# Spread searches, a shift row made through DRAM, and a turn by transposes

**Trace summary.** The page is one execution under the profiler, slowest core; times in us unless marked ns, Lnnn a source line. Parts: engine busy times, 40 slices in busy tenths (PEclk is TensorE's granted clock), DMA queues, the critical chain, the costliest instruction groups (busy, mean ns, idle before and its releaser), DMA issues.

```text
span 3720.8 us, 60161 instructions
## 1 busy us (share of the span) xinstructions
PE 3496.1 (94%) x15304; PEld 2079.9 (56%) x15304; DVE 2235.9 (60%) x3567; ACT 1815.4 (49%) x3073; POOL 2285.8 (61%) x1732
## 2 busy tenths in 40 slices
PE   6999999999999989999899999999999999999974
PEld 5555565556555565555655556555565556555542
DVE  6666366654666556664666646666466665666543
ACT  4444454445545555454554445454455545544531
POOL 2666556664666737777466665776556665666732
PEclk9999999999999999999999999999999999999986
DMA  4000120002222242222422223222232224122278
GB/s 136 11 13 8 45 69 21 20 16 91 83 71 74 69 134 64 70 70 69 128 77 76 76 73 104 77 76 73 93 106 75 76 63 121 50 77 71 66 233 266
DMA packets 215667, 296.93 MB, mean 80 GB/s; under 512 B 79537, under 2 KB 80049, under 8 KB 215473
## 3 DMA queue, kind: packets, MB, share of 16 engines
q1 hardware_dynamic: 215472, 294.70, 26.6%
HBM read 185.60 MB, written 83.89 MB: 72 GB/s over the span
## 4 chain that ended last, share of the span: by engine, by line
PE 79%; DVE 9%; issue 6%; ACT 2%; DMA 2%; POOL 1%; DVEq 0%; ACTq 0%; SPq 0%; POOLq 0%
PE sum_bank L1061 25%; PE max_bank L874 12%; PE score_bank L939 11%; PE score_bank L941 10%; DVE tile_max L712 6%; PE score_bank L904 4%; PE side_bank L904 3%; PE side_bank L992 3%; ACT probs L576 1%; PE side_bank L1007 1%; PE side_bank L952 1%; PE side_bank L892 1%; PE side_bank L954 1%; PE side_bank L1009 1%; DVE cqueries L778 1%
## 5 line engine op out<-in xcount | busy, mean ns | idle before, releaser
L463 POOL TENSOR_TENSOR pool_total<-pool_total,probs 128x512 f32<-128x512 f32 x1408 | 1808.1, 1284 | 737.9 <-ACT probs L576 660.6
L712 DVE TENSOR_REDUCE tile_max<-max_bank 128x1 f32<-128x512 f32 (+1 forms) x1920 | 1295.7, 689 | 869.9 <-PE max_bank L874 837.2
L576 ACT ACTIVATE probs<-score_bank 128x512 f32<-128x512 f32 x2048 | 1203.6, 599 | 1074.1 <-PE score_bank L941 1038.9
L1061 PE MATMUL sum_bank<-probs,values 128*64 128x512 f32 x4096 | 935.4, 598 | 0.0
L939 PE MATMUL score_bank<-queries,keys_high 128*128 (+1 forms) x2048 | 859.8, 420 | 43.7 <-ACT probs L576 30.8
L874 PE MATMUL max_bank<-keys_high,search_q 128*128 128x512 f32 x1792 | 815.7, 456 | 17.2 <-DVE tile_max L712 1.6
L941 PE MATMUL score_bank<-queries_shift,keys_low 128*128 128x512 f32 x2048 | 815.6, 398 | 0.0
L1061 PEld LDWEIGHTS sum_bank<-probs,values 128*64 128x64 f32 x4096 | 271.2, 136 | 531.4 <-issue 473.0
L874 PEld LDWEIGHTS max_bank<-keys_high,search_q 128*128 128x128 f32 x1792 | 338.9, 189 | 359.2 <-DVE tile_max L712 160.0
L939 PEld LDWEIGHTS score_bank<-queries,keys_high 128*128 128x128 f32 x2048 | 390.6, 191 | 225.2 <-ACT probs L576 114.1
L941 PEld LDWEIGHTS score_bank<-queries_shift,keys_low 128*128 128x128 f32 x2048 | 390.3, 191 | 71.7 <-issue 3.3
(11 more groups left out here) (158 smaller groups left out, 3206.6 us busy)
## 6 DMA issues: line engine op xcount, KB each, us to landing
x_in<-in_x SPq DMA_DIRECT2D x64, 1024.0 KB, 5.7
resid<-in_x SPq DMA_DIRECT2D x56, 1024.0 KB, 5.5
out<-resid SPq DMA_DIRECT2D x56, 1024.0 KB, 4.4
search_q<-queries SPq DMA_DIRECT2D x64, 256.0 KB, 3.0
lat_in<-lat_scratch SPq DMA_DIRECT2D x120, 128.0 KB, 3.1
mix_in<-lat_scratch SPq DMA_DIRECT2D x112, 128.0 KB, 3.2
mix_in<-clat_scratch SPq DMA_DIRECT2D x112, 128.0 KB, 3.3
queries_shift<-queries SPq DMA_DIRECT2D x64, 128.0 KB, 4.4
```

The lines of the kernel that those rows point to most:

```text
L463: nc.gpsimd.tensor_tensor(pool_total[:, :], pool_total[:, :], probs[:, t % NE, :], ALU.add)\
L576: nc.scalar.activation(probs[:, t % NE, :], score_bank[t % 2][:, :], ACT.Exp).then_inc(probs_ready, 1)
L712: nc.vector.reduce_max(out, searched[:, :], AX.X).then_inc(max_taken, 1)
L1061: mm(sum_bank[half, :], values[:, u, :], probs[:, u % NE, :], start=u < 2, stop=u >= KEYTILES - 2).then_inc(probs_used, 1)
```

**Old kernel.**

| what | before |
|---|---|
| the profiled execution: time / span | 3722.62 us / 3720.8 us |
| mean granted clock of TensorE | 0.975 |
| busy: TensorE / its weight loads | 94% / 56% |
| busy: VectorE / ScalarE / GpSimd | 60% / 49% / 61% |
| chain of waits: TensorE / VectorE / issue / ScalarE / DMA | 79% / 9% / 6% / 2% / 2% |
| chain, line 1061 (values) / 874 (searches) | 25% / 12% |
| chain, VectorE line 712 (maximum of a search) | 6% |
| line 1061: instructions, busy | 4096, 935.4 us |
| line 712: instructions, mean | 1920, 689 ns |
| TensorE's wait for the probabilities (line 939 on line 576) | 30.8 us, 71 times |
| TensorE's wait for the row maximum (line 882 on line 716) | 28.9 us, 8 times |

**Computes.**

```python
def casual_attention(q, k, v):
    score = jnp.einsum('bcn,bcm->bnm', q, k)
    score = jax.nn.softmax(score, axis=-1)
    return jnp.einsum('bnm,bcm->bnc', score, v)
th = conv1x1(feature_map, w_theta).reshape(B, L, HW)
ph = conv1x1(feature_map, w_phi).reshape(B, L, HW)
g = conv1x1(feature_map, w_g).reshape(B, L, HW)
lat = casual_attention(th, ph, g).reshape(B, L, H, W)
sa_out = gamma_sa * conv1x1(lat, w_o) + feature_map
enc = conv1x1(sa_out, w_theta).reshape(B, L, HW)
phi_c = concepts.T[None]
lat2 = casual_attention(enc, phi_c, phi_c).reshape(B, L, H, W)
out = gamma_moca * conv1x1(lat2, w_o) + sa_out
```

**Patch.** The 32 searches of a block are no longer packed into the first 26 steps of the block before. Ten are done in the last ten steps of the block two before, one each, and 22 in the first 22 steps of the block before, one each; the first block of a batch does all 32 for the next block in its first 22 steps. The maximum is negated on VectorE, stored to DRAM and loaded back as a row by single elements (4 bytes), in place of four matmuls on TensorE and a copy on ScalarE. The two halves of the values' bank are added by VectorE (`fold_sums`) where a matmul with a folded identity did that; the block's result is then turned in step 5, by four transposes of 65 rows and four transposes of the 128 x 512 sums of probabilities, which VectorE then adds up along the free axis. The diff, cut to its core:

```diff
-SHIFT_STEP = 27
-SEARCHED = [min(SEARCHES, -(-(t + 1) * SEARCHES // 26)) for t in range(KEYTILES)]
+EARLY = 10
+def search_plan(first, late):
+    plan = [[] for _ in range(KEYTILES)]
+    due = KEYTILES - EARLY
+    for t in range(due):
+        lo, hi = (t * SEARCHES // due, (t + 1) * SEARCHES // due) if first else (t + EARLY, t + EARLY + 1)
+        plan[t] = [(1, i) for i in range(lo, hi)]
+    if not late:
+        for t in range(due, KEYTILES):
+            plan[t] = [(2, t - due)]
+    return plan
...
                 attend(b, 0, 0, side, first=True)
-                with loop(0, (BLOCKS - 2) // 2) as pair:
+                with loop(0, (BLOCKS - 4) // 2) as pair:
                     attend(b, 2 * pair + 1, 1, side)
                     attend(b, 2 * pair + 2, 0, side)
+                with loop((BLOCKS - 4) // 2, (BLOCKS - 2) // 2) as pair:
+                    attend(b, 2 * pair + 1, 1, side)
+                    attend(b, 2 * pair + 2, 0, side, late=True)
                 attend(b, BLOCKS - 1, 1, side, last=True)
...
+            def load_shift_row(b, j):
+                done = counted(b * (BLOCKS - 1) + j)
+                sp.wait_ge(top_ready, done)
+                sp.dma_start(shift_store[j % 2, :, :], raw(neg_max[:, :])).then_inc(shift_stored, 16)
+                sp.wait_ge(shift_stored, counted(16 * done))
+                row = raw(queries_shift[64:65, j % 2, :]).rearrange("a (s p) -> a s p", s=SUBS)
+                sp.dma_start(row, shift_load[j % 2:j % 2 + 1, :, :], allow_slow_non_contiguous=True)\
+                  .then_inc(row_loaded[j % 2], 16)
...
             def attend(b, j, side):
+                if j < BLOCKS - 2:
+                    load_next(b, j)
...
                 if j < BLOCKS - 1:
                     load_side(b, j + 1, side)
-                if j < BLOCKS - 2:
-                    load_next(b, j)
+                if j < BLOCKS - 1:
+                    load_shift_row(b, j + 1)
...
-                nc.scalar.activation(sums_t[:, :], sum_bank[:, :], ACT.Copy).then_inc(sums_copied, 1)
+                nc.scalar.activation(sums_t[0:LATENT, :], sum_bank[LATENT:PART, :], ACT.Copy).then_inc(sums_copied, 1)
...
                     exp_scores(b, j, t)
-                    if t == SHIFT_STEP + LEAD - 1 and not last:
-                        copy_shift(b, j + 1, 1 - parity)
...
+            def negate_max(b, j):
+                done = b * (BLOCKS - 1) + j
+                dve.wait_ge(row_max_ready, b * BLOCKS + j + 1)
+                if not (isinstance(done, int) and done == 1):
+                    dve.wait_ge(shift_stored, 16 * (done - 1))
+                nc.vector.tensor_scalar(neg_max[:, :], raw(row_max[:, :]), -1.0, None, ALU.mult).then_inc(top_ready, 1)
...
+            def fold_sums(b, j):
+                kb = b * BLOCKS + j
+                dve.wait_ge(sums_copied, kb + 1)
+                nc.vector.tensor_tensor(sums_t[0:LATENT, :], sum_bank[0:LATENT, :], sums_t[0:LATENT, :],
+                                        ALU.add).then_inc(sums_folded, 1)
...
                 dve.wait_ge(sums_turned, kb + 1 + FIRST)
-                nc.vector.reciprocal(inv[:, :], turned[:, :, LATENT]).then_inc(inv_ready, 1)
+                nc.vector.tensor_reduce(row_sum[:, :], side_bank[0][:, :].rearrange("p (s m) -> p s m", s=SUBS),
+                                        AX.X, ALU.add).then_inc(row_sum_ready, 1)
+                dve.wait_ge(row_sum_ready, kb + 1)
+                nc.vector.reciprocal(inv[:, :], row_sum[:, :]).then_inc(inv_ready, 1)
...
                     if not last:
-                        for i in range(done, SEARCHED[t]):
-                            take_max((n + 1) * SEARCHES + i, tile_max[:, i % SUBS, i // SUBS:i // SUBS + 1],
+                        for ahead, i in plan[t]:
+                            if ahead == 2 and i == 0:
+                                dve.wait_ge(row_max_ready, n + 2)
+                            take_max((n + ahead) * SEARCHES + i, tile_max[:, i % SUBS, i // SUBS:i // SUBS + 1],
                                      max_bank[i % 2])
...
+                            if i == SEARCHES - 1:
+                                finish_max(n + 1)
+                    if not last and t == KEYTILES - EARLY:
+                        negate_max(b, j + 1)
+                    if t == DVE_FOLD and not first:
+                        fold_sums(b, j - 1)
...
-            def turn(b, j, s):
+            def turn(b, j):
                 kb = b * BLOCKS + j
-                if s == 0:
-                    pe.wait_ge(sums_copied, kb + 1 + FIRST)
-                    pe.wait_ge(probs_added, (kb + 1) * DVE_SUMS)
-                    pe.wait_ge(lat_ready, kb + FIRST)
-                at = s * (LATENT + 1)
-                mm(side_bank[1][:, at:at + LATENT], sums_t[:, s * PART:(s + 1) * PART], fold[:, :],
-                   start=True, stop=True)
-                last = mm(side_bank[1][:, at + LATENT:at + LATENT + 1], total[:, s * PART:(s + 1) * PART],
-                          ones[:, :], start=True, stop=True)
-                if s == SUBS - 1:
-                    last.then_inc(sums_turned, 1)
+                pe.wait_ge(lat_ready, kb + FIRST)
+                pe.wait_ge(probs_added, (kb + 1) * DVE_SUMS)
+                pe.wait_ge(sums_folded, kb + 1 + FIRST)
+                for s in range(SUBS):
+                    nc.tensor.transpose(side_bank[1][:, s * (LATENT + 1):(s + 1) * (LATENT + 1)],
+                                        sums_t[0:LATENT + 1, s * PART:(s + 1) * PART],
+                                        ident[0:LATENT + 1, 0:LATENT + 1])
+                for s in range(SUBS):
+                    last = nc.tensor.transpose(side_bank[0][:, s * PART:(s + 1) * PART],
+                                               total[:, s * PART:(s + 1) * PART], ident[:, :])
+                last.then_inc(sums_turned, 1)
...
-                        if t == SHIFT_STEP:
-                            shift_row(kb + 1)
+                    if not last and plan[t]:
+                        planned(*plan[t][0])
...
                             pe.wait_ge(shift_loaded[1 - parity], 16 * (b * (BLOCKS // 2) + (j + 1) // 2 + 1))
-                            pe.wait_ge(shift_taken, kb + 2)
+                            pe.wait_ge(row_loaded[1 - parity],
+                                       16 * (b * (BLOCKS // 2 - parity) + (j + 2 - parity) // 2))
...
                         if t == AV - 1:
-                            pe.wait_ge(sums_copied, kb + FIRST)
+                            pe.wait_ge(sums_folded, kb + FIRST)
...
-DVE_TURN = 6
-PE_TURN = {2: 0, 3: 1, 4: 2, 5: 3}
+DVE_FOLD, DVE_TURN = 3, 7
+PE_TURN = {5: 0}
```

More of the change, by code:

```diff
@@ L65, in attention_kernel @@
     clat_dram = nc.dram_tensor("clat_scratch", (BATCH, PIXELS * LATENT), fp32).ap()
+    shift_dram = nc.dram_tensor("shift_scratch", (2, BLOCK), fp32).ap()
+    shift_store = shift_dram.rearrange("a (p s) -> a p s", s=SUBS)
+    shift_load = shift_dram.rearrange("a (p s) -> a s p", s=SUBS)
     lat_store = lat_dram.rearrange("b (j s p c) -> b j p s c", j=BLOCKS, s=SUBS, p=PART)
@@ L111, in attention_kernel @@
         row_max = sb("row_max", [PART, SUBS], fp32r)
+        neg_max = sb("neg_max", [PART, SUBS], fp32r)
         probs = sb("probs", [PART, NE, BLOCK])
@@ L117, in attention_kernel @@
         inv = sb("inv", [PART, SUBS])
+        row_sum = sb("row_sum", [PART, SUBS])
         lat_out = sb("lat_out", [PART, SUBS, LATENT])
@@ L167, in attention_kernel @@
         shift_loaded = [sem(f"shift_loaded{i}") for i in range(2)]
-        sums_copied, sums_turned = sem("sums_copied"), sem("sums_turned")
+        top_ready, shift_stored = sem("top_ready"), sem("shift_stored")
+        row_loaded = [sem(f"row_loaded{i}") for i in range(2)]
+        sums_copied, sums_folded, sums_turned = sem("sums_copied"), sem("sums_folded"), sem("sums_turned")
+        row_sum_ready = sem("row_sum_ready")
         inv_ready, lat_ready = sem("inv_ready"), sem("lat_ready")
@@ L483, in mix_low_step, with attend @@
                                         raw(lane.mix_split[64:128, :]), ALU.subtract).then_inc(mix_low, 1)
-            def attend(b, j, parity, side, first=False, last=False):
+            def attend(b, j, parity, side, first=False, last=False, late=False):
                 n = b * BLOCKS + j
@@ L556, in copy_sums @@
                 act.wait_ge(sums_turned, kb + FIRST)
-                nc.scalar.activation(sums_t[:, :], sum_bank[:, :], ACT.Copy).then_inc(sums_copied, 1)
+                nc.scalar.activation(sums_t[0:LATENT, :], sum_bank[LATENT:PART, :], ACT.Copy).then_inc(sums_copied, 1)
             def copy_shift(b, j, parity):
-                act.wait_ge(shift_ready, b * BLOCKS + j + 1)
+                act.wait_ge(shift_ready, b + 1)
                 nc.scalar.activation(queries_shift[64:65, parity, :], max_bank[0][0:1, :], ACT.Copy)\
@@ L662, in _ @@
```

(46 more changed lines are left out.)

**Forecast.** TensorE's order of work was taken to set the time (busy 94% of the span). Savings of 2.8 us times 56, less 12 us, made 145 us; 30 us given back for VectorE led to 3605 us, range 3555 to 3700.

**Outcome.** Run time went down by 1.0%.

The kernel takes 3686.44 us (median of 4 runs, 3680.72 to 3687.91) where the one before took 3721.89 us: a ratio of 0.9899, with a 95% interval of 0.9887 to 0.9910. That is 35 us off.

What follows compares the result with a forecast made beforehand.

Steps and rivals of the forecast that it cites:

- search pairs that no longer stall: Doubled searches in a block's steps: a pair loses about 0.33 us to the maximum; 1.5 us taken for each of 56 blocks.
- the shorter turn: Turn of a block's result on TensorE: 1.8 us before, 0.75 us allowed for the new eight transposes, saving about 1.0 us.
- the four matmuls of the row: The shift row's four small matmuls leave TensorE, saving about 0.3 us a block.
- 12 us for the first blocks: First block of each batch doubles ten steps, giving back about 1.5 us eight times.
- 30 us for VectorE: Sums' fold and wide reduction, 0.7 us each on VectorE, which also searches while adding outputs; 30 us given back.
- the strongest danger: Shift row through DRAM: 5 us late in each block would cost 280 us, ending near 3885 us; expected in time.

**Why the prediction was wrong in size.**

The forecast was 3605 us, in a range of 3555 to 3700 us; the kernel takes 3686 us. The direction was right and the time lies in the range, but of a forecast gain of 117 us only 35 us came. The forecast took 1.5 us a block for search pairs that no longer stall, 1.0 us for the shorter turn and 0.3 us for the four matmuls of the row, times 56 blocks; it took off 12 us for the first blocks and 30 us for VectorE. The step that failed is that addition, "2.8 us times 56, less 12 us": it counted what leaves TensorE's sequence, and the waits in it, as gained, and put the wait for the exponentials that stood behind them at nothing. In a full block, one with all side work, the change saves 0.61 us, not 2.8 us.

**The main cause: the wait for the exponentials was next in line.** There are two score banks, so the score of a step waits until the exponential of two steps before has read its bank. In the kernel before, the matmuls of the turn and the stalled search pairs gave ScalarE that time. TensorE's weight loads waited 114.1 us for exponentials; they wait 160.6 us with the new turn alone, 151.3 us with the spread searches and the row alone, and 206.7 us with both. These waits are partly hidden, so their sum is not the loss. What the loss is, two more kernels show: with the exponential cut to half its columns in both (598 to 385 ns), the same change is worth 70.5 us instead of 35.5 us. As much again as the change brought was held back by this wait, and it was held back where the side work is (the concept attention and the output of earlier batches, done between the steps): the six batches with all of it gain 35.4 us by the change where they gained 1.3 us, while the first two gain 35.9 us where they gained 32.7 us. The Trainium skill, Perfetto Trace Analysis, section "Matmuls", asks that matmul groups rotate through PSUM banks so that emptying one overlaps the next. In this kernel two banks did not hide the emptying, which takes 0.6 us here on an engine that has other copies to do; no run had more banks.

**The collision on VectorE.** The searches moved into the steps in which VectorE adds the outputs of an earlier batch. The forecast allowed 30 us for all of VectorE's new work, and that term was near its size: TensorE waited up to 0.8 us in a block before its last output product, because the second add now came behind two maxima and a sum, and with that one add moved a step earlier, and nothing else changed, the kernel took 3664.13 us, 22 us less. It is a real loss of the change, but not one that the forecast lacked.

**The search pairs.** Two searches in one step lose 0.33 us to the maximum between them. That was read rightly, but 1.5 us for a block was too much for most blocks: a full block has three pairs back to back, about 1 us (in the first batch there are five); in other doubled steps a product of the turn or of the concepts stood between the searches and covered the wait. With the old turn put back, the spread searches and the row through DRAM bring 9 us (3713.81 us), hardly any of it in a full block (47.71 against 47.81 us); what the first two batches gain, the first blocks and the changes of the other six mostly give back.

**The turn.** Its length on TensorE was read rightly, 1.8 us replaced by 0.7 us. With the exponential halved in both kernels the quarter of a block that holds the turn saves 1.56 us in place of 0.96 us, room for the two searches fewer (0.46 us) and all of the 1.1 us. With the turn changed alone, on the old search plan, the kernel gained 8 us (3715.19 us), since a second search pair and the exponentials took the place of the matmuls that left. On top of the spread searches it brought 27 us. At the ends of the batches the longer chain (copy, fold, transposes, sum, reciprocal) costs something: TensorE waits 9.8 us for the folded sums and 11.9 us in place of 6.7 us for the divided result.

**The first blocks.** The first block of a batch does ten searches more, which the seventh does no longer; the searches alone would be 2.3 us either way. In the batches with all side work the first block grew by 4.6 us, so 2.3 us come on top, where 1.5 us were allowed; the trace has TensorE waiting 17.9 us in all for maxima, where it was 1.6 us, once for 1.4 us.

**The row through DRAM**, taken as the strongest danger, was no cost: the store lands in 1.4 us, the load goes out 7.8 us before the row is needed, and TensorE never waits for it.

**Where the gain came from.** The first two batches and the tail (the work behind the last attention), which have little or no side work, gave 36.3 us of the 37.6 us between the two traces. A count of 56 equal blocks, taken from one block, missed that: a middle block of the first batch saves 3.83 us, more than the 2.8 us forecast, one of the last six batches 0.61 us. Blocks with full side work had fewer stalled pairs, met the collision on VectorE, and are where the exponentials held the gain back.

What stays open: the wait for the exponentials and the collision on VectorE were not removed together, so it is not shown that they, the pairs and the ends of the batches make up the whole gap. Nor was it tested whether a third score bank would do what the shorter exponential did. The first blocks and the ends of the batches were read from the traces alone.

**What to carry to other kernels.**

Before a wait is counted as gain, look for the wait that stands ready behind it: for each engine that feeds or empties the same buffers, ask when its part would have been done anyway. Two changes that each uncover a wait that the other one shortens can be worth little alone and more together (8 and 9 us alone, 35 us together), so a part that measures as nothing need not be useless. When work is spread into steps that were free of it, list what the receiving engine already does there, and move what others wait for ahead of it.

**What the runs showed of the hardware that was not expected.**

A wait costs TensorE more than its own length. TensorE's weight loads in after, for a score behind a running search and for one that waited:

```profile
1648.54 0.19 PEld L1000 LDWEIGHTS score_bank<-queries,keys_high 128*128 128x128 f32 x1
...
1649.84 0.19 PEld L1000 LDWEIGHTS score_bank<-queries,keys_high 128*128 128x128 f32 x1 [0.65 <-ACT probs L613]
```

The first score's weights are loaded from 1648.54 on, under the search before it; its products start at 1648.77 and 1649.00, 0.23 us apart. The second one's weights are loaded only when the wait has ended, so its first product (1649.85) has to wait for them, and the second follows 0.33 us later (1650.18). The Trainium skill, TensorE: Matmul & The Clock Gate, Part 1, says that weight loads are pulled ahead of matmuls in flight; the rows agree where a matmul is running (the load at 1648.54 under the search that began at 1648.43), and a wait ends that lead.

At the end of a batch the clock falls, in both kernels. The timeline of TensorE in after, and two stretches of the same trace (us; busy us and count by engine; granted clock; DMA share; GB/s):

```profile
1738.81 0.47 PE L1013 MATMUL side_bank<-ident,sums_t 65*128 65x65 f32 x4 [1.64 <-DVE sums_t L813]
...
1741.56 2.05 PE L965 MATMUL side_bank<-x_high,w_g_split 128*128 128x512 f32 x4 [1.84 <-DVE lat_out L826]
1743.41 1.91 PE L965 MATMUL score_bank<-x_low,w_tp_high 128*128 128x512 f32 x4
```

```profile
1734.00:1741.50 7.50, 3.59 (x20) 2.09 (x16) 1.98 (x4) 0.59 (x1) 0.00 (x0) 0.96 0.69 224
1741.50:1748.50 7.00, 6.94 (x18) 5.49 (x19) 1.02 (x2) 3.12 (x5) 1.31 (x1) 0.55 0.10 21
```

After waits of 1.64 and 1.84 us close together, the granted clock fell from 0.96 to 0.55, near the lower level of 1.2 GHz, and four 512-column products took 1.85 us (1741.56 to 1743.41) where four took 1.00 us before the fall (1735.08 to 1736.08 in the same trace). In the kernel before, with waits of 0.50 and 1.04 us at the same place, the clock stayed at 1.00 there, but fell a few microseconds later, behind a longer wait for the queries of the searches:

```profile
1781.36 0.49 PE L867 MATMUL max_bank<-keys_high,search_q 128*128 x1 [3.79 <-DMA search_q<-queries]
```

```profile
1772.60:1779.00 6.40, 4.88 (x20) 3.67 (x20) 2.03 (x3) 4.06 (x5) 2.39 (x1) 1.00 0.10 25
1779.00:1786.00 7.00, 4.64 (x17) 4.07 (x18) 1.96 (x3) 0.38 (x1) 0.00 (x0) 0.76 0.67 206
```

So the longer chain at the end of a batch moved the fall and did not bring it. Added up from the traces over the seven changes between batches, the time lost to the clock (one less the granted share, times the length) is 39.3 us before and 44.4 us after; it is 39.3 us with the new turn, and so the longer chain, alone, and 44.4 us with the old turn and the spread searches. Over the whole execution it is 93.7 and 93.9 us.

Loading a row of 512 elements by elements of 4 bytes, behind four loads of 128 KB each in the same queue, was early enough by far here.
